# Graph convolution with a selective feed-forward part: the order of work where the second convolution hands over to the feed-forward part

### Which function is being tuned?

```python
N, D, E, H = 50000, 256, 50000, 1024          # dst is sorted; KSEL = N // 2 - 1 rows are selected
def sage(x, Wl, b, Wr):
    agg = segment_sum(x[src], dst, N) / maximum(count, 1)[:, None]
    return agg @ Wl + b + x @ Wr
h  = relu(sage(layernorm(x), W1_l, b1, W1_r))          # first convolution
x1 = x + sage(h, W2_l, b2, W2_r)                       # second convolution
z  = layernorm(x1)
weights = z @ wr + br                                  # one router weight a row
sel = top_k(weights, N // 2)[:N // 2 - 1]              # the last of the top half is dropped
y  = gelu(z[sel] @ F1 + fb1) @ F2 + fb2
out = x1 + z                                           # "base", for every row
out[sel] += y * weights[sel]
```

### What does the change do?

SyncE stores the statistics of the first 92 groups two groups sooner in its order, and no longer waits for the base rows of those groups ahead of it; GpSimd has that wait instead. VectorE answers the lane sums (`between`) after the router part of the group rather than ahead of it, takes the third list of eight rows per lane in the second feed-forward turn, and puts the first normalised rows (`norm_c(0)`) ahead of the router parts of groups 97 to 99. ScalarE makes the high parts of the first feed-forward rows and then the base rows of groups 97 and 98 ahead of all eight hidden blocks, and the square root and base rows of group 99 behind them. TensorE transposes the first rows ahead of the dense products of group 99. `router_b` is only cut in two (`rstd_b` is its first part).

```diff
@@ -341,16 +341,13 @@
                     load_h(2 * i + s + 2, s, False)
                     store_base(2 * i + s - 3, 1 - s)
                     load_xb(2 * i + s - 1, 1 - s, False)
+            sp.wait_ge(b["tab"], HEAD_GROUPS)
+            sp.wait_ge(c["stat_out"], 16)
+            store_stats(0, HEAD_COLS, c["stat_out"])
             for g in range(NG - 4, NG - 2):
                 load_h(g + 2, g % 2, False)
                 store_base(g - 3, (g - 3) % 2)
                 load_xb(g - 1, (g - 1) % 2, False)
-
-            sp.wait_ge(b["tab"], HEAD_GROUPS)
-            for s in range(2):
-                sp.wait_ge(b[f"st{s}"], 32 * (HEAD_GROUPS // 2))
-            sp.wait_ge(c["stat_out"], 16)
-            store_stats(0, HEAD_COLS, c["stat_out"])
             for g in range(NG - 2, NG + 3):
                 store_base(g - 3, (g - 3) % 2)
                 if g - 1 < NG:
@@ -522,6 +519,8 @@
 
             HEAD_PAIRS = HEAD_OCTS - 1
             pool.wait_ge(c["stat_out"], 32)
+            for s in range(2):
+                pool.wait_ge(b[f"st{s}"], 32 * (HEAD_GROUPS // 2))
             for n in range(3):
                 fetch_selected(n, n % 2, n // 2 + 1, n < 2, head=True)
             for i in range(HEAD_PAIRS - 1):
@@ -921,7 +920,7 @@
                 v.tensor_tensor(stat[:, ds(TN * g, TN), 1], RR[0:R, s, 0:TN], rcp[:, s, :], ALU.mult)
                 then(v.tensor_scalar(stat[:, ds(TN * g, TN), 2], wdot[:, s, :], br_col[:, 0:1], None, ALU.add))
 
-            def router_b(g, s, ends=True):
+            def rstd_b(g, s):
 
                 dve.wait_ge(b["sqrt"], g + 1)
                 v.reciprocal(RR[0:R, s, 0:TN], RT[0:R, s, 0:TN]).then_inc(b["rstd"], 1)
@@ -929,6 +928,10 @@
                 v.tensor_scalar(RP[0:R, s, 0:TN], RR[0:R, s, 0:TN], 1.0, None, ALU.add)
                 v.scalar_tensor_tensor(NMR[0:R, s, 0:TN], MV[0:R, s, 0:TN, 0], -1.0, RR[0:R, s, 0:TN],
                                        ALU.mult, ALU.mult).then_inc(b["nmr"], 1)
+
+            def router_b(g, s, ends=True):
+
+                rstd_b(g, s)
                 dots(s).then_inc(b["dot"], 1)
                 if ends:
                     edge_ends(g + 4, s, b, False)
@@ -946,12 +949,12 @@
                 if not first:
                     x1_b(g - 2, s, turn - 1, spread)
                 low_parts(g, s, b, range(KD, 2 * KD))
-                if between is not None:
-                    between()
                 if first:
                     edge_ends(g + 2, s, b, False)
                 else:
                     router_b(g - 2, s, not last)
+                if between is not None:
+                    between()
 
             repair(fa, False)
             dve.wait_ge(fa["done"], 1)
@@ -1006,10 +1009,8 @@
             turn_b(NG - 3, 1, NG // 2 - 2, False)
             next_eight(1, head_key)
             turn_b(NG - 2, 0, NG // 2 - 1, False, True)
-            next_eight(2, head_key)
             low_parts(NG - 1, 1, b, range(2 * KD))
             x1_b(NG - 3, 1, NG // 2 - 2)
-            router_b(NG - 3, 1, False)
 
 
             hi, lo, above, equal, flip, bits = wo[0], wo[1], wo[2], wo[3], wo[4].bitcast(i32), wgb[0].bitcast(i32)
@@ -1206,25 +1207,26 @@
                     add_c(n + 1, 1 - s)
                 if search:
                     between(n, 3)
+                if search and first:
+                    next_eight(2, head_key)
                 result_c(n, s, turn, first, 0)
                 if not last:
                     low_c(n + 1)
                 result_c(n, s, turn, first, 1)
 
             norm_c(0, 0, 0, True)
+            router_b(NG - 3, 1, False)
+            x1_b(NG - 2, 0, NG // 2 - 1)
             low_c(0)
-            x1_b(NG - 2, 0, NG // 2 - 1)
+            router_b(NG - 2, 0, False)
             hidden_c(0, range(2))
-            router_b(NG - 2, 0, False)
             x1_b(NG - 1, 1, NG // 2 - 1)
-            hidden_c(0, range(2, 4))
+            hidden_c(0, range(2, KH))
+            norm_c(1, 1, 0, True)
+            add_c(0, 0, True)
             router_b(NG - 1, 1, False)
-            hidden_c(0, range(4, 6))
-            add_c(0, 0, True)
-            hidden_c(0, range(6, KH))
-            norm_c(1, 1, 0, True)
+            result_c(0, 0, 0, True, 0)
             add_c(1, 1, True)
-            result_c(0, 0, 0, True, 0)
             low_c(1)
             result_c(0, 0, 0, True, 1)
             dve.wait_ge(b["base"], NG)
@@ -1426,7 +1428,8 @@
             turn_b(NG - 6, 0, NG // 2 - 3, 4, slots=TN + 1)
             for g in range(NG - 5, NG - 1):
                 turn_b(g, g % 2, g // 2, 4)
-            turn_b(NG - 1, 1, NG // 2 - 1, 4, True)
+            high_parts(NG - 1, 1, b, False, range(2 * KD))
+            sqrt_b(NG - 3, 1)
 
 
             def high_c(n, first):
@@ -1453,14 +1456,12 @@
                     high_c(n + 1, False)
 
             high_c(0, True)
-            hidden_c(0, True, range(2))
+            rows_b(NG - 3, 1, NG // 2 - 2, False)
             sqrt_b(NG - 2, 0)
-            hidden_c(0, True, range(2, 4))
             rows_b(NG - 2, 0, NG // 2 - 1, False)
+            hidden_c(0, True)
             sqrt_b(NG - 1, 1)
-            hidden_c(0, True, range(4, 6))
             rows_b(NG - 1, 1, NG // 2 - 1, False)
-            hidden_c(0, True, range(6, KH))
             high_c(1, False)
             repair(fb, True)
             for n in range(1, 2 * HEAD_OCTS):
@@ -1640,12 +1641,12 @@
             for g in range(NG - 6, NG - 1):
                 inputs_b(g + 1, (g + 1) % 2, (g + 1) // 2, False)
                 outputs_b(g, g % 2, False, g - (NG - 6) if g in (NG - 5, NG - 4) else 0)
-            outputs_b(NG - 1, 1, False)
-
 
             def rows_c(n, s, first):
                 pe.wait_ge(c["x2"], n + 1)
-                if not first:
+                if first:
+                    pe.wait_ge(b["lo"], 2 * KD * NG)
+                else:
                     pe.wait_ge(c["loT"], KD * n)
                 transposes(X2[:, s], c["T"])
 
@@ -1719,8 +1720,9 @@
                         pe.wait_ge(c["tied"], 4)
                 return between, answered
 
+            rows_c(0, 0, True)
+            outputs_b(NG - 1, 1, False)
             pe.wait_ge(q["w_lo"], len(weights))
-            rows_c(0, 0, True)
             turn_c(0, 0, True)
             repair(fb, True)
             for n in range(1, 2 * HEAD_OCTS):
```

### Where does the old version spend its time?

How to read it: one execution, slowest core, us unless ns; L and a number is a source line. 1 busy time by engine, 2 the same in 40 slices (tenths; PEclk the granted TensorE clock), 3 DMA queues, 4 the chain that set the end, 5 groups by cost and what they waited for, 6 DMA issues and landing times.

```text
span 3115.8 us, 76806 instructions
## 1 busy us (share of the span) xinstructions
PE 3010.6 (97%) x23436; PEld 2905.3 (93%) x23437; DVE 2341.6 (75%) x7803; ACT 1940.2 (62%) x3933; POOL 2052.9 (66%) x2341
## 2 busy tenths in 40 slices
PE   2999999999998999999999998999999999999998
PEld 2999999999998999999999988898999999989997
DVE  7888888888875999999999987876555555555543
ACT  2988888888884666666666655444544445445443
POOL 5666666666645565656666555777777777777873
PEclk9999999999999999999999999999999999999999
DMA  5777777777766888888888873211222112222220
GB/s 136 189 194 191 194 195 194 195 194 194 192 175 176 239 238 235 241 235 241 232 240 237 238 215 89 51 42 41 48 42 46 41 40 47 43 45 51 45 50 22
DMA packets 471653, 448.14 MB, mean 144 GB/s; under 512 B 172093, under 2 KB 426780, under 8 KB 471574
## 3 DMA queue, kind: packets, MB, share of 16 engines
q1 hardware_dynamic: 341574, 259.34, 29.9%
q0 software_dynamic: 127600, 184.74, 24.8%
q10 hardware_dynamic: 2400, 3.15, 0.3%
HBM read 316.97 MB, written 130.37 MB: 144 GB/s over the span
## 4 chain that ended last, share of the span: by engine, by line
PE 76%; POOL 11%; issue 8%; DVE 2%; DMA 1%; ACT 1%; SPq 1%; POOLq 0%; DVEq 0%; ACTq 0%
PE ps L1514 15%; PE ps L1516 15%; PE ps L1515 15%; PE ps L1528 14%; PE ps L1521 6%; POOL sb_HB L422 4%; PE ps L1668 3%; PE ps L1669 3%; PE ps L1670 3%; POOL sb_SG L422 2%; POOL result L504 2%; POOL rest_rows L511 2%; PE ps L1543 2%; POOL sb_pool_scrap L386 0%; POOL sb_G L422 0%
## 5 line engine op out<-in xcount | busy, mean ns | idle before, releaser
L422 POOL DMA_INDIRECT sb_G<-hidden,sb_idx x500 | 522.8, 1046 | 215.8 <-issue 174.8
L422 POOL DMA_INDIRECT sb_G<-in_x,sb_idx x500 | 523.3, 1047 | 175.4 <-issue 175.1
L714 DVE TENSOR_TENSOR sb_U<-ps,sb_U 128x500 fp32r<-128x500 f32 x800 | 501.7, 670 | 179.9 <-ACT sb_U L1282 179.0
L1282 ACT ACTIVATE sb_U<-ps 128x500 fp32r<-128x500 f32 x800 | 436.3, 587 | 264.3 <-PE ps L1528 200.9
L1528 PE MATMUL ps<-sb_S,sb_G 128*128 128x100 f32 x4000 | 483.2, 277 | 36.2 <-ACT sb_G L1301 21.6
L1528 PEld LDWEIGHTS ps<-sb_S,sb_G 128*128 128x128 f32 x4000 | 470.6, 195 | 37.8 <-issue 20.1
L1161 DVE TENSOR_TENSOR sb_U<-sb_GL,sb_U 128x500 fp32r<-128x500 f32 x408 | 277.5, 682 | 268.6 <-ACT sb_U L1447 266.1
L1514 PE MATMUL ps<-sb_f_hi,sb_U 128*125 128x256 f32 x1632 | 464.5, 285 | 8.0 <-DVE sb_U L1161 7.7
L1515 PE MATMUL ps<-sb_f_lo,sb_U 128*125 128x256 f32 x1632 | 460.0, 282 | 0.0
L1516 PE MATMUL ps<-sb_f_hi,sb_U 128*125 128x256 f32 x1632 | 459.3, 281 | 0.0
L1446 ACT ACTIVATE sb_GL<-ps,sb_fb_col 128x500 f32<-128x500 f32 x408 | 277.4, 680 | 230.8 <-PE ps L1670 185.4
(11 more groups left out here) (303 smaller groups left out, 8719.1 us busy)
## 6 DMA issues: line engine op xcount, KB each, us to landing
sb_X<-in_x SPq DMA_DIRECT2D x200, 448.0 KB
hidden<-sb_O SPq DMA_DIRECT2D x100, 448.0 KB
sb_X<-hidden SPq DMA_DIRECT2D x100, 448.0 KB
result<-sb_O SPq DMA_DIRECT2D x100, 448.0 KB
sb_X<-in_x SPq DMA_DIRECT2D x200, 52.0 KB
sb_edge_tab<-edge_records SPq DMA_DIRECT2D x500, 2.0 KB
sb_G<-in_x,sb_idx POOLq DMA_INDIRECT x500
sb_G<-hidden,sb_idx POOLq DMA_INDIRECT x500
```

What stands on the lines that cost most here:

```text
L422: gp.indirect_dma_start(out=out_t[:, j], out_offset=None, in_=table, in_offset=bass.IndirectOffsetOnAxis(ap=offsets[:, j:j + 1], axis=0), ...
L714: v.tensor_tensor(lo[:, s, d, :], banks[bank][:, 0:GN], hi[:, s, d, :].bitcast(fp32), ALU.subtract).then_inc(e["lo"], 1)
L1282: s_.activation((XTH if own else ATH)[:, s, d, :], banks[bank][:, 0:GN], ACT.Copy).then_inc(e["hi"], 1)
```

### How fast was the old version?

| | us |
|---|---|
| median of 3 runs (3117.27 to 3121.88) | 3121.41 |
| the profiled execution | 3117.58 |
| its span | 3115.8 |
| TensorE busy (matmuls) | 3010.6 (97%) |
| VectorE busy | 2341.6 (75%) |
| ScalarE busy | 1940.2 (62%) |
| GpSimd busy | 2052.9 (66%) |

### Did it help?

Change in run time: -0.45%.

The changed kernel took 3107.75 us (median of 6 runs, 3104.21 to 3107.98) beside 3120.11 us before (6 runs): a ratio of 0.9955, 95% interval 0.9945 to 0.9965. The medians differ by 12.4 us.

The account below looks back on a forecast made before the run. TensorE was taken to be held up twice at the passage and mostly to set the pace behind it. Gains of 3, 8, 2 and 2 us less 1.5 us gave about 13.5 us: 3108 us, range 3100 to 3117.

Parts of the forecast that it names:

- The lane sums: TensorE's stretch from 1850 us: VectorE's idle wait for the sums gets filled with router work; 3 of 7.8 idle us won.
- The list of eight: Third list of eight rows, now made in the second feed-forward turn: costs about 1.5 us there.
- The unbroken gelus: First feed-forward turn: eight hidden blocks run unbroken, first F1 product to last wait falls from 20.7 to some 12.5, 8 us won.
- The first rows ahead of group 99's products: First feed-forward rows on TensorE: the 1.55 us low-part wait hides behind dense products; with idle time ahead of transposes, 2 us.
- The granted clock: TensorE after the first-turn hold-up: clock of 0.74 costs 2.6 us in 10; 2 us counted back.
- The condition: First rows must come in time: sooner store lets GpSimd fetch after its last gather, rows normalised near 1884, not 1895.7 us.
- The feared case: First rows late; group 99's products and VectorE's router parts wait behind them: about 3129 us; slower by over 0.2% given 0.06.
- That what is won lasts to the end: Behind the passage TensorE mostly sets the pace, so the gain, about 13.5 us in sum, should last to the end.

### Why was the prediction right in its time and wrong in its shares?

The main cause of the gain is that waits were removed in two places, of about equal weight. One is VectorE's wait for TensorE's lane sums: moved behind the router part alone, in the kernel before, it brings 8.0 us (3112.24 against 3120.24 us; by the interval of the ratio 4.4 to 10.6). The other is the broken first feed-forward turn: with the lane part put back in the changed kernel, 6.3 us are left (3115.51 against 3121.81 us; 4.7 to 10.6, with single runs near 3113 and near 3118 us and none between), and of the changed kernel's gain 5.6 us go when ScalarE alone takes its gelus in the old, broken order. VectorE's new order in that turn was never undone by itself, so how the 6.3 us divide between the two engines is not shown. The total, 3107.75 us, is close to the 3108 us that were forecast, but by luck: two misses offset each other.

- **The lane sums: the step that failed.** The prediction counted 3 us for them, and 1.5 us against it for the list of eight that moved into the second turn: 1.5 us net. With both moved alone, 8.0 us were measured, and with the sums moved alone 8.0 us as well; the lower end of its interval, 4.4 us, is still above the 3 us. The cause was right, and the term was mis-sized, because only the stretch from 1850 us was read. VectorE waited twice, 5.75 us at 1839 to 1845 us and 2.77 us ahead of 1857.3 us; the first, larger wait lies where TensorE was still fully busy, and looked harmless. But VectorE's work of the following groups was late by it, and TensorE paid for that up to 25 us later, in three waits of 2.67, 1.95 and 3.15 us that ended between 1854 and 1870 us. 5.9 us of the 8.5 us of waiting went, and the transposes of group 99 came 4.8 us sooner in the changed kernel and 6.4 us sooner with the sums alone moved.
- **The list of eight** was to cost 1.5 us in its new place. With the list and without it the lane part brought the same 8.0 us. In the profile of the changed kernel TensorE waits 0.7 and 0.4 us for a low part in the third and fourth turns, and the third takes 24.67 us between transposes where it took 23.75 us before: about 1 us. Three of the four other kernels with the list in the second turn show the same (24.64 to 24.73 us), the fourth does not (23.76 us).
- **The unbroken gelus** were to shorten the stretch from the first F1 product to the last wait for a hidden block from 20.7 to about 12.5 us, 8 us won. It became 15.7 us: 5.0 us won. The terms that were named, 1.35 us of products and eight blocks of 1.15 us, add up to only 10.6 us; the rest of the 12.5 us was not accounted for. Two things were left out. ScalarE makes group 98's base rows and loads the gelu's table only then, so that the first gelu starts 3.5 us after the first F1 product, not the 1.35 us of six products; and VectorE does group 99's sums between the low parts, for which ScalarE stands 2.16 us. With square roots and base rows put between the gelus again the kernel took 3115.02 us, 5.6 us less gain; its trace has a stand of ScalarE of 3.36 us that the kernel before does not have, so this is not the price of the table loads and base rows alone. The Trainium skill, in "ScalarE: Activation LUTs" under "What ACT_TABLE_LOAD costs", gives about 1283 ns for a load and about 1380 ns more for a drain at each switch. The load is 1.28 us in these traces too; no drain shows, since the square root starts 0.01 us after its load has ended (1895.80 + 1.28, then 1897.09 us, in the kernel with the gelus broken up), and the load starts 0.02 us after the gelu ahead of it.
- **The first rows ahead of group 99's products** were counted at 2 us. From the transposes of group 99 to the first F1 product the time fell by 1.9 us (18.26 to 16.35 us), and with that order alone undone the kernel took 3110.34 us, 2.5 us less gain. This term held.
- **The granted clock** was to give 2 us back after the turn. From the last wait for a hidden block to the next transposes the time fell from 9.5 to 7.6 us, and the clock there rose from 0.74 to 0.90 and more. This held.
- **The condition.** The prediction made the sooner store the condition of the early rows. It is not the condition, but more than a reserve: with the store put back, TensorE waited 4.62 us for the first rows, and the stretch from the transposes of group 99 to those of the second turn took 43.92 us, not 39.68 us, yet the time was still 10.9 us shorter than before. The store comes 8.1 us sooner in the same place, since ScalarE's base rows, for which SyncE waits ahead of it, depend on VectorE. The feared case, group 99's products held behind late rows, was seen only at that size.
- **That what is won lasts to the end** held roughly for the medians (12.4 us). In the profiled execution 13.56 us were won at the second turn and 9.6 us were left at the end; 0.9 us of the difference lies between the transposes of the third and the fourth turn, and TensorE stood 6.5 us for low parts of the rows between 2410 and 2795 us, where it stood 3.4 us before, in code that the change doesn't touch. Why VectorE has them later there stays open.

In the two traces, of before and of the changed kernel, the terms close: 4.8 us in the convolution, 1.9 us up to the first F1 product, 5.0 us in the hidden blocks and 1.8 us behind them are the 13.56 us by which the second turn's transposes came sooner after those of group 96, but for rounding.

### What carries over to other kernels?

An engine that asks another for an answer and stands until it comes runs up a backlog, and the engine that sets the end can pay for it some 25 us later, though it was fully busy while the other one stood: look for the longest waits of the engine that is full next, not only for idle time of the engine that sets the end. Put work that is due anyway between the question and the answer. And when an engine has two functions with different tables, count what else is queued between the blocks, as the first block of an unbroken run still waits for what stands ahead of it, and a block within it for the other engine's work.

### What did the runs show of the hardware?

TensorE lost time to its granted clock unevenly for the same work. In the changed kernel and in five of the six kernels of the experiments, all but the one in which VectorE answers the lane sums ahead of the router part again, TensorE waits 2.19 or 2.20 us for VectorE ahead of group 98's neighbour sums. From group 98's transposes to group 99's it then took 11.66 us where the clock of 1860 to 1870 us was 1.00 (the kernel before with the lane sums and the list moved), 13.29 to 13.31 us where it was 0.83 (four kernels, all on the same path there), and 14.89 us at 0.68 (the changed kernel). Three of those four have the changed kernel's own order there, and still differ from it by 1.6 us; so that the whole 3.2 us between the first and the last are chance, not the change, is likely, though each kernel was profiled only once. A single profile of a difference like the 12.4 us measured here can then mislead by a quarter of it.

Two levels show in the kernel with the store put back: TensorE's products of 256 columns start 0.12 us apart ahead of its stand of 4.62 us and 0.21 us apart right behind it. The Trainium skill, in "TensorE: Matmul & The Clock Gate" under "What's actually happening", says that the clock is at one of two levels, 1.2 or 2.4 GHz, and that where it changes varies from run to run. The two spacings agree with the first; the spread between kernels of one order fits the second, though one profile of each cannot show it.
